# Products of two key blocks in one piece: six pieces per group for twelve, with other buffer counts

## What was changed

Products are issued only after the units of the even blocks, and then for two blocks, one right behind the other. So that the probabilities of both are still there, there are 4 probability buffers for 3; values and copied-out numerators have 2 buffers for 3, which takes the same memory in all. The waits that guard the buffers follow, and the buffers are laid out in another order.

```diff
-    qs, ks, vs = [None] * 3, [None] * 3, [None] * 3
+    qs, ks, vs = [None] * 3, [None] * 3, [None] * 2
...
-    probs = [sb(f"probs{n}", [P, GH, CH]) for n in range(3)]
-    oev = [sb(f"oev{u}", [P, SEQ]) for u in range(3)]
...
+    probs = [sb("probs0", [P, GH, CH])]
+    vs[1] = sb("vs1", [P, KT, GH, SLOT])
+    probs += [sb(f"probs{n}", [P, GH, CH]) for n in range(1, 4)]
+    oev = [sb(f"oev{u}", [P, SEQ]) for u in range(2)]
...
                 if b == 4 and exists(g + 1):
-                    pool.wait_ge(summed, at(nkb * (g.n - 1)))
+                    pool.wait_ge(summed, at(nkb * g.n))
                     copy_values(pool, g + 1)
...
-                act.wait_ge(stored[g.u], at(16 * GH * g.turn))
-                act.wait_ge(den_placed[g.u], at(16 * GH * g.turn))
-            act.activation(oev[g.u][:, half * CH:(half + 1) * CH], os_[half][:], ACT.Copy).then_inc(o_copied, 1)
+            if exists(g + (-2)):
+                old = g + (-2)
+                act.wait_ge(stored[old.u], at(16 * GH * (old.turn + 1)))
+                act.wait_ge(den_placed[old.u], at(16 * GH * (old.turn + 1)))
+            act.activation(oev[g.n % 2][:, half * CH:(half + 1) * CH], os_[half][:], ACT.Copy).then_inc(o_copied, 1)
...
                     if n == 0:
-                        act.wait_ge(summed, at(nkb * g.n + b - 2))
+                        act.wait_ge(summed, at(nkb * g.n + b - 3))
...
-                    if (b, n) == (0, 1) and exists(g + (-1)):
-                        products(g + (-1), nkb - 2)
-                    if (b, n) == (half_blocks, 1):
-                        products(g, half_blocks - 2)
                 if b == 0 and exists(g + (-1)):
+                    products(g + (-1), nkb - 2)
                     products(g + (-1), nkb - 1)
-                if b > 0 and b not in (half_blocks - 1, nkb - 1):
+                if b > 0 and b % 2 == 0:
+                    products(g, b - 2)
                     products(g, b - 1)
```

More of the change, by code:

```diff
@@ L1178, in attention @@
     assert (NG - 1) % 3 == 0
-    qs, ks, vs = [None] * 3, [None] * 3, [None] * 3
+    qs, ks, vs = [None] * 3, [None] * 3, [None] * 2
     for u in (1, 2):
         qs[u], ks[u] = sb(f"qs{u}", [MROWS, GH, SEQ], BF16), sb(f"ks{u}", [MROWS, GH, SEQ], BF16)
-    for u in (1, 2):
-        vs[u] = sb(f"vs{u}", [P, KT, GH, SLOT])
-    probs = [sb(f"probs{n}", [P, GH, CH]) for n in range(3)]
-    oev = [sb(f"oev{u}", [P, SEQ]) for u in range(3)]
-    den = [sb(f"den{u}", [P, SEQ // SLOT]) for u in range(3)]
-    rcp = [sb(f"rcp{u}", [P, SEQ // SLOT]) for u in range(3)]
     turned = sb("turned", [GH * KT, P])
@@ L1190, in attention @@
     mparts = [sb(f"mparts{u}", [GH * KT, 3, P], BF16) for u in range(3)]
+    probs = [sb("probs0", [P, GH, CH])]
+    vs[1] = sb("vs1", [P, KT, GH, SLOT])
+    probs += [sb(f"probs{n}", [P, GH, CH]) for n in range(1, 4)]
+    oev = [sb(f"oev{u}", [P, SEQ]) for u in range(2)]
+    den = [sb(f"den{u}", [P, SEQ // SLOT]) for u in range(3)]
+    rcp = [sb(f"rcp{u}", [P, SEQ // SLOT]) for u in range(3)]
     vs[0] = sb("vs0", [P, KT, GH, SLOT])
@@ L1259, in copy_values @@
         src = s.v_all[:, ds((g.n // HGS) * KT, KT), ds((g.n % HGS) * (GH * HD), GH * HD)]
-        pool.tensor_copy(vs[g.u][:, :, :, 0:HD], src.rearrange("p j (c r) -> p j c r", r=HD)).then_inc(v_copied, 1)
+        pool.tensor_copy(vs[g.n % 2][:, :, :, 0:HD], src.rearrange("p j (c r) -> p j c r", r=HD)).then_inc(v_copied, 1)
     def ones(pool, u):
-        pool.memset(vs[u][:, :, :, HD:SLOT], 1.0).then_inc(vones, 1)
-        pool.wait_ge(vones, at(2 * u + 1))
+        if u < 2:
+            pool.memset(vs[u][:, :, :, HD:SLOT], 1.0).then_inc(vones, 1)
+            pool.wait_ge(vones, at(2 * u + 1))
         pool.memset(ks[u][ROWS:MROWS, :, :], 1.0).then_inc(vones, 1)
-        pool.wait_ge(vones, at(2 * u + 2))
+        pool.wait_ge(vones, at(min(2 * u + 2, 5)))
     def ready_group0(pool):
@@ L1352, in store @@
                 sp.dma_start(s.att_num[ds(head + c * HD, HD), ds(tok, SEQ)],
-                             oev[g.u][SLOT * c:SLOT * c + HD, :]).then_inc(stored[g.u], 16)
+                             oev[g.n % 2][SLOT * c:SLOT * c + HD, :]).then_inc(stored[g.u], 16)
                 sp.dma_start(den[g.u][SLOT * c:SLOT * (c + 1), :],
-                             oev[g.u][SLOT * c + HD:SLOT * c + HD + 1, :]).then_inc(den_placed[g.u], 16)
+                             oev[g.n % 2][SLOT * c + HD:SLOT * c + HD + 1, :]).then_inc(den_placed[g.u], 16)
         def store_inverse(g):
@@ L1395, in slot @@
                     pool.sem_inc(apart, 1)
-                    part = probs[b % 3][:, :, 0:P]
+                    part = probs[b % 4][:, :, 0:P]
                     pool.affine_select(out=part, in_=part, compare_op=ALU.is_ge, fill=0.0, base=0,
@@ L1409, in copy_out @@
             act.wait_ge(summed, at(nkb * g.n + (4 if half == 0 else nkb)))
-            if isinstance(g.turn, int) and g.turn == 0:
-                pass
-            else:
-                act.wait_ge(stored[g.u], at(16 * GH * g.turn))
-                act.wait_ge(den_placed[g.u], at(16 * GH * g.turn))
-            act.activation(oev[g.u][:, half * CH:(half + 1) * CH], os_[half][:], ACT.Copy).then_inc(o_copied, 1)
+            if exists(g + (-2)):
[3 more added lines that the diff above has]
+            act.activation(oev[g.n % 2][:, half * CH:(half + 1) * CH], os_[half][:], ACT.Copy).then_inc(o_copied, 1)
         def slot(g):
@@ L1422, in slot @@
                     if n == 0:
-                        act.wait_ge(summed, at(nkb * g.n + b - 2))
+                        act.wait_ge(summed, at(nkb * g.n + b - 3))
                     hp = len(heads)
-                    act.activation(probs[b % 3][:, heads[0]:heads[0] + hp, 0:width],
+                    act.activation(probs[b % 4][:, heads[0]:heads[0] + hp, 0:width],
                                    es[exp_bank(g, unit)][:, 0:hp * width].rearrange("p (h w) -> p h w", w=width),
@@ L1461, in products @@
             for c in range(GH):
-                last = nc.tensor.matmul(os_[half][SLOT * c:SLOT * (c + 1), start:CH], vs[g.u][:, j, c, :],
-                                        probs[b % 3][:, c, 0:width], start=(j == 0),
+                last = nc.tensor.matmul(os_[half][SLOT * c:SLOT * (c + 1), start:CH], vs[g.n % 2][:, j, c, :],
+                                        probs[b % 4][:, c, 0:width], start=(j == 0),
                                         stop=(j == (half + 1) * CH // P - 1))
@@ L1467, in tensor @@
         first_scores(pe, FIRST[-1], len(first_stream))
-        pe.wait_ge(vones, at(6))
+        pe.wait_ge(vones, at(5))
         def slot(g):
```

## The program it belongs to

```python
qkv = target @ w_qkv
q, k, v = jnp.split(qkv, 3, axis=-1)          # each to (b, 16 heads, t, 16)
scores = jnp.einsum('bhqd,bhkd->bhqk', q, k) * (1.0 / np.sqrt(HD))
causal = (jnp.arange(t)[:, None] >= jnp.arange(t)[None, :]).astype(scores.dtype)
scores = scores * causal - (1.0 - causal) * NEG
attn = jax.nn.softmax(scores, axis=-1)
out = jnp.einsum('bhqk,bhkd->bhqd', attn, v)
```

## The kernel as it stood

| | |
|---|---|
| time, median of 3 | 1052.54 us (1051.71 to 1053.01) |
| time of the profiled execution | 1052.71 us |
| its span | 1051.0 us |
| busy: TensorE matmul / VectorE / ScalarE / GpSimd | 1003.4 / 809.9 / 525.6 / 262.2 us |
| products (L1462): 1536 instructions | 166.1 us |
| scores for the probabilities (L1446): 768 | 223.0 us |
| scores for the maxima (L1292): 768 | 234.8 us |
| reads of the maxima on VectorE (L1319): 608 | 365.8 us |
| exponentials on ScalarE (L1425): 608 | 312.4 us |

### One profiled run, no edit

How to read it: one execution, slowest core, us unless ns; L and a number is a source line. 1 busy time by engine, 2 the same in 40 slices (tenths; PEclk the granted TensorE clock), 3 DMA queues, 4 the chain that set the end, 5 groups by cost and what they waited for, 6 DMA issues and landing times.

```text
span 1051.0 us, 18447 instructions
## 1 busy us (share of the span) xinstructions
PE 1003.4 (95%) x6114; PEld 607.1 (58%) x6114; DVE 809.9 (77%) x1804; ACT 525.6 (50%) x1027; POOL 262.2 (25%) x290
## 2 busy tenths in 40 slices
PE   6999999999977999999999999999987999999998
PEld 4678878787654444444444444444332777777776
DVE  6776867686765888888888888888847788888775
ACT  4225432543132677777777777777767432323210
POOL 1012221222224122222111111112322544345211
PEclk9999999999987899999999999999988999999999
DMA  7201101131041222232222222222220111100001
GB/s 230 69 1 61 61 19 41 61 100 53 29 119 64 61 73 73 73 74 70 59 57 58 59 68 72 73 74 73 56 88 5 52 60 61 59 27 35 21 21 40
DMA packets 55057, 64.30 MB, mean 61 GB/s; under 512 B 13776, under 2 KB 37312, under 8 KB 54976
## 3 DMA queue, kind: packets, MB, share of 16 engines
q1 hardware_dynamic: 54384, 62.47, 21.0%
q10 hardware_dynamic: 592, 0.80, 0.2%
HBM read 41.30 MB, written 21.23 MB: 60 GB/s over the span
## 4 chain that ended last, share of the span: by engine, by line
PE 86%; DVE 6%; issue 3%; ACT 2%; DMA 1%; POOL 1%; SPq 0%; DVEq 0%; POOLq 0%; ACTq 0%
PE bank L346 38%; PE bank L1462 14%; PE bank L1446 13%; PE bank L1292 12%; PE bank L1295 3%; PE bank L338 2%; PE bank L785 2%; DVE b_neg L1319 1%; ACT b_probs L1425 1%; DMA v_all<-L_ffn_w_experts 1%; PE bank L736 1%; DVE c_acc L982 1%; POOL a_part L469 0%; DVE a_acc L982 0%; PE bank L846 0%
## 5 line engine op out<-in xcount | busy, mean ns | idle before, releaser
L1319 DVE TENSOR_REDUCE b_neg<-bank 128x1 f32<-128x512 f32 (+3 forms) x608 | 365.8, 653 | 62.1 <-PE bank L1295 35.0
L1425 ACT ACTIVATE b_probs<-bank 128x512 f32<-128x512 f32 (+1 forms) x608 | 312.4, 576 | 128.8 <-PE bank L1446 126.3
L1292 PE MATMUL bank<-b_ks,b_qs 96*128 96x512 bf16 (+3 forms) x768 | 234.8, 336 | 14.6 <-DVE b_neg L1319 8.7
L1446 PE MATMUL bank<-b_qs,b_ks 99*128 99x512 bf16 (+3 forms) x768 | 223.0, 333 | 2.3 <-ACT b_probs L1425 1.9
L346 PE MATMUL bank<-we,a_xt 128*128 128x512 f32 x768 | 190.4, 401 | 1.6 <-DVE a_acc L982 1.6
L346 PE MATMUL bank<-we,c_xt 128*128 128x512 f32 x768 | 187.7, 399 | 1.2 <-DVE c_acc L982 1.2
L1398 POOL TENSOR_SCALAR_AFFINE_SELECT b_probs<-b_probs 128x512 f32<-128x512 f32 x128 | 81.9, 640 | 367.6 <-ACT b_probs L1425 367.5
L1462 PE MATMUL bank<-b_probs,b_vs 128*32 128x512 f32 (+3 forms) x1536 | 166.1, 505 | 1.2 <-POOL b_probs L1398 1.0
L346 PEld LDWEIGHTS bank<-we,c_xt 128*128 128x128 f32 x768 | 141.9, 189 | 32.6 <-DVE c_acc L982 1.7
L346 PEld LDWEIGHTS bank<-we,a_xt 128*128 128x128 f32 x768 | 142.4, 191 | 31.0 <-DVE a_acc L982 1.5
L1446 PEld LDWEIGHTS bank<-b_qs,b_ks 99*128 99x128 bf16 x768 | 65.8, 98 | 159.2 <-ACT b_probs L1425 118.0
(11 more groups left out here) (135 smaller groups left out, 884.1 us busy)
## 6 DMA issues: line engine op xcount, KB each, us to landing
b_qs<-q_parts SPq DMA_DIRECT2D x96, 128.0 KB, 3.0
b_ks<-k_parts SPq DMA_DIRECT2D x96, 128.0 KB, 3.1
q_parts<-a_part SPq DMA_DIRECT2D x16, 384.0 KB, 2.7
k_parts<-a_part SPq DMA_DIRECT2D x16, 384.0 KB, 2.7
att_num<-b_oev SPq DMA_DIRECT2D x64, 64.0 KB, 2.2
c_num<-att_num SPq DMA_DIRECT2D x8, 512.0 KB
c_rec<-att_rec SPq DMA_DIRECT2D x16, 256.0 KB
out<-xs SPq DMA_DIRECT2D x8, 512.0 KB, 3.1
```

Of the source, the lines that this page charges most:

```text
L1292: last = nc.tensor.matmul(ms[bank][:, a * width:(a + 1) * width], qs[g.u][0:ROWS, c, i * P:(i + 1) * P], ks[g.u][0:ROWS, c, lo:lo + width] ...
L1319: dve.tensor_reduce(dst, ms[bank][:, 0:len(heads) * width].rearrange("p (h w) -> p h w", w=width), AX.X, ALU.max, negate=True).then_inc(mr ...
L1425: act.activation(probs[b % 3][:, heads[0]:heads[0] + hp, 0:width], es[exp_bank(g, unit)][:, 0:hp * width].rearrange("p (h w) -> p h w", w= ...
L1446: last = nc.tensor.matmul(es[exp_bank(g, unit)][:, a * width:(a + 1) * width], ks[g.u][:, c, j * P:(j + 1) * P], qs[g.u][:, c, first_q:fir ...
```

## A guess before measuring

TensorE was taken as the limit in the middle of the attention, busy 100 us of 100. Joins were to save about 22 us and waits return 13, net 9 us: 1043 us, range 1032 to 1052.

## Timing with the edit

The edit hardly moved the run time (-0.34%).

The changed kernel takes 1048.38 us (median of 6, 1046.94 to 1051.72) against 1052.24 us: a ratio of 0.9966, 95% interval 0.9951 to 0.9981. That is 3.9 us, clear of the noise, but less than half of the 9 us that were forecast.

A forecast was written before the change was run, and what follows sets the result against it.

The forecast's parts named there:

- that fewer value and numerator buffers cost nothing: In the attention: the fewer value and numerator buffers should cost nothing, as releases come a block or a group ahead of use.
- What a join saves: Product pieces on TensorE: each join of two saves 0.23 us, at 95 joins about 22 us.
- What comes back as waits: TensorE waits: 0.3 us at each of two widest pairs, 0.2 us at numerator copies; 0.8 us per group, 13 in all.
- the shorter pairs have five or six units and should not wait: Before the shorter joined pairs TensorE emits only five or six units of scores, so no waits for VectorE there.
- The number of groups: In the attention: 16 groups, with 95 joins in all and waits of 0.8 us in each group.

## Afterwards

### Why the prediction was wrong

**The outcome.** Joining two product pieces into one, six times per group of four heads, brings about 7 us, and the new buffers lose 3 to 4 of them where the attention begins. With the new buffers and the old order of the products the kernel takes 1056.72 us (1.0036 of before); the change as a whole takes 1048.38 us (0.9966), and 0.9966/1.0036 = 0.993 is 7.3 us for the joins. With one short memset put back, which writes ones over ones and takes the long cast away, the changed kernel takes 1046.47 us (0.9927): 1.9 us less by the medians, 4.1 by the ratios.

**The step that failed: that fewer value and numerator buffers cost nothing.** The prediction looked only at when the buffers are released, and there it was right: with the buffers alone a group takes 28.56 us, 28.57 before. It overlooked that the third value buffer also had an instruction of its own, a 0.52 us memset of its ones on GpSimd. That memset stood between two memsets of 3.51 us each, just when VectorE casts a group's maxima to bf16, for which the first group's scores for the probabilities wait, and behind which VectorE's next reads stand. A cast that meets a memset ends 0.07 to 0.08 us after that memset does: before, the first one at 338.56 behind the long memset (end 338.49) and the second at 339.14 behind the short one (end 339.06). Without the short one the second cast meets the second long memset and takes 3.21 us for 0.23; TensorE waits 5.42 us for 2.44. A cast of 3.21 or 3.22 us showed in the profiles of all four kernels without the short memset, and one of 0.23 us in both with it. The Trainium skill's page "SBUF — State Buffer", section "SBUF: two separate sides", says that VectorE, in a performance mode that uses two ports, and GpSimd share a port pair under an exclusive lock, held for the whole instruction. The traces agree: the casts end with the memset, whichever it is.

The cast accounts for 3.0 us. From the copy of the turned maxima to the first copy of a numerator it took 21.8 us before, 25.1 with the buffers alone and 26.4 in the changed kernel: 0.3 and 1.6 us more than the cast explains. This rest was not isolated. It fits that TensorE, after the longer wait, stays longer at the lower of its two clock levels (1.2 GHz): from 340 to 360 us the mean granted clock was 0.66 with the buffers alone and 0.57 in the changed kernel, against 0.74 with the short memset back, where the stretch took 21.6 us.

**What a join saves: right.** It was put at 0.23 us, 0.14 behind a piece and 0.09 ahead. The joined pieces measure one such overhead for two: 512 and 384 columns hold the array for 1.65 us, which is 7 x 0.215 + 0.14. The Trainium skill's page "TensorEngine Tiling (Array Packing)", section "Key Properties", says that a change of the tiling mode drains TensorE. This agrees with the trace, where products in 32-column parts between full-width scores pay 0.23 us per visit, not per key block; that the drain makes up all of it is not shown.

**What comes back as waits: the size nearly right, the place half wrong, and so in part by luck.** Forecast were 0.8 us per group: 0.3 ahead of each of the two widest pairs of key blocks, where VectorE's reads of the maxima fall behind, and 0.2 where ScalarE copies a numerator out. A group measured 28.11 us against 27.19 if all six joins kept their 0.23 us: 0.92 come back. The mechanism was right. With VectorE reading half of each unit a group takes 27.37 us, so 0.74 of the 0.92 us were TensorE waiting for VectorE's three banks, and the waits for ScalarE that are left come to 2.3 us over ten groups. But the prediction had the waits for VectorE at the two widest pairs alone. With those two taken apart, the group still takes 28.13 us: the two long joins bring 0.02 us where they save 0.46, and the four others lose half of theirs, 0.48 of 0.92. The step "the shorter pairs have five or six units and should not wait" left out that VectorE does 1.47 us of turning and splitting of maxima and a 0.33 us reciprocal in front of one of these pairs, and reaches it without slack. That this is where they lose is read from the trace; it was not tried by itself.

**The number of groups: a little high.** The saving was multiplied by 16. In the two profiles the changed kernel gains 6.4 us (from 5.4 behind to 0.95 ahead) over the 13.5 groups between the second and the 29th of 32 numerator copies, two to a group, and nothing over the rest: 58.1 us from that copy to the last in both. There work of the next layer is mixed in, and TensorE is no longer the limit: from 760 to 800 us it is busy for 32.9 of 40 us before and 33.5 after.

**The sum.** Joins 13.5 x 0.46 = 6.2 us, buffers -3 to -4: 2 to 3 us by the profiles, 3.9 measured with an interval of 2.0 to 5.2. The forecast of 9 was too high by some 3 us for the waits and the last groups, and by 3 to 4 for the start. Without the loss at the start the forecast would have been off by about a third.

### What to carry to other kernels

When a change takes a buffer away, go through every instruction that names it, its setting up too: a half-microsecond memset can be what lets another engine in between two long ones. When work on the bounding engine is bunched to save switches, the engines that it feeds are idle during the bunch and behind afterwards; with VectorE 85% busy and banks three deep here, two thirds of the saving came back. The length of a burst is not all that counts: the two longest gave back all they saved, but the four others gave back half, where one of them met extra work of the fed engine. Run the new buffers with the old order: that one run splits a small net gain into its two parts.

### What the runs showed of the hardware

A small VectorE cast (0.21 us alone) lasted until the GpSimd memset that it met had ended, up to 3.22 us. A VectorE tensor_tensor of two SBUF tiles did not mind a memset (0.28 us inside the one from 339.12 us, before), but took 0.63 instead of 0.28 us from 485.33 us on in the changed kernel, where GpSimd's select of probabilities, which reads SBUF, ran from 485.19 to 485.83 us. The Trainium skill's page "SBUF — State Buffer", section "SBUF: two separate sides", states this too: two SBUF inputs collide only with a GpSimd operation that reads. It takes VectorE 0.35 us per group in the changed kernel, while TensorE runs the second of the two widest pairs, and was not foreseen; what it costs the kernel was not tried by itself, and it may be a part of the 0.44 us that the two long joins give back. With the two widest pairs apart, or with the old order of the products, the same instruction takes 0.28 us.
